# Row maxima of attention unit 0 computed inside the last QKV token block

## The diff under test

In the last token block of QKV the order becomes K, V, Q. There the K stack and the query stack of unit 0 are loaded into the space of a token-block buffer that is no longer read, the 64 turns of unit 0 are spread between the matmuls of seven Q tiles (positions 2 to 8), in three PSUM banks that are free by then, and the maxima are transposed and stored to the query stack during the last Q tile. Attention begins with the transposed scores of unit 0. All 64 turns of unit 1 now run inside unit 0, six to a step from its third step on, followed by the first 12 of unit 2. The V head and the query stack of unit 1 are the first loads of attention. Some small buffers of the down stage move into the same shared space, and its gate row is held as two halves.

```diff
-        hT = [[sb(f"hT0_{n}", [P, FT, NB], F32R) for n in ("hi", "lo")], [i[1] for i in hT_1]]
+        hT = [[hT0_hi, sb("hT0_lo", [P, FT, NB], F32R)], [i[1] for i in hT_1]]
...
+        GH, SR = HQ // HKV, 3 * DH
+        NTURN = GH * BT * (T // NB)
+        ks0, qs0 = kq0[0:SR + 2, 0:T], kq0[0:SR + 2, T:2 * T].rearrange("p (h t) -> p h t", h=GH)
+        cmax0, rmax0 = sb("chunk_max0", [P, NTURN]), sb("row_max0", [P, GH * BT])
+        mT0 = [sb(f"max_T0_{n}", [GH * BT, P], F32R) for n in ("hi", "lo")]
...
+        TILES0 = range(MK, MT - 1)
+        TERM_N = FT * len(TERMS)
+
+        def sequence(b):
+
+            return list(range(MT)) if b < QB - 1 else list(range(MQ, MT)) + list(range(MQ))
+
+        def first_turns(p, i):
+
+            if p not in TILES0:
+                return range(0)
+            n, total = (p - MK) * TERM_N + i, len(TILES0) * TERM_N
+            return range(n * NTURN // total, (n + 1) * NTURN // total)
+
+        def turn0_bank(q):
+
+            return (tr[:, 0:NB], tr[:, NB:2 * NB], modp[:])[q % 3]
...
+            sp.wait_ge(v_acc, BT * (QB - 1))
+            sp.wait_ge(qk_stored[0], 32 * (MT * (QB - 1) // 2))
+            for r, n in enumerate((0, 0, 1)):
+                sp.dma_start(qs0[r * DH:(r + 1) * DH].bitcast(F32),
+                             q_dram[n].rearrange("(h d) t -> d h t", d=DH)[:, 0:GH, 0:NB].bitcast(F32)).then_inc(q0_loaded, 16)
+            sp.wait_ge(qk_stored[0], 32 * (MT * (QB - 1) // 2 + 1))
+            for r, n in enumerate((0, 1, 0)):
+                sp.dma_start(ks0[r * DH:(r + 1) * DH, :].bitcast(F32), k_dram[n, 0:DH, :].bitcast(F32)).then_inc(k0_loaded, 16)
+            sp.wait_ge(mT0_done, 1)
+            for n in range(2):
+                sp.dma_start(qs0[SR + n:SR + n + 1].bitcast(F32), mT0[n][:].bitcast(F32)).then_inc(m0_stored, 16)
+            sp.wait_ge(m0_stored, 32)
...
-                for m in range(MT):
+                for m, dst in enumerate(sequence(b)):
                     cc = b * MT + m
                     pool.wait_ge(qk_evac, cc + 1)
                     for n in range(2):
-                        pool.dma_start(qk_dst[m][n, :, b * NB:(b + 1) * NB].bitcast(F32),
+                        pool.dma_start(qk_dst[dst][n, :, b * NB:(b + 1) * NB].bitcast(F32),
...
+            def first_turn(q):
+                v.wait_ge(s0_ready, q + 1)
+                nc.vector.reduce_max(cmax0[:, q:q + 1], turn0_bank(q), AX.X).then_inc(s0_used, 1)
+
+            def first_row_max():
+                v.wait_ge(s0_used, NTURN)
+                nc.vector.reduce_max(rmax0[:], cmax0[:].rearrange("p (r k) -> p r k", k=T // NB), AX.X).then_inc(rmax0_done, 1)
+
+            def first_max_rows():
+                src = tr[0:GH * BT, 0:P]
+                v.wait_ge(mT0_ready, 1)
+                nc.vector.tensor_copy(mT0[0][:], src).then_inc(mT0_hi, 1)
+                v.wait_ge(mT0_hi, 1)
+                nc.vector.tensor_tensor(mT0[1][:], src, mT0[0][:].bitcast(F32), ALU.subtract).then_inc(mT0_done, 1)
...
+                    if b == QB - 1:
+                        if m == 0:
+                            v.wait_ge(v_acc, BT * (QB - 1))
+                            nc.vector.memset(ks0[SR:SR + 2, :].bitcast(F32), -1.0).then_inc(neg_rows, 1)
+                        for i in range(TERM_N):
+                            for q in first_turns(m, i):
+                                first_turn(q)
+                        if m == TILES0[-1]:
+                            first_row_max()
+                        if m == MT - 1:
+                            first_max_rows()
...
+            def first_turn(q):
+                h, qt, kc = q // 16, q // 4 % 4, q % 4
+                if q == 0:
+                    pe.wait_ge(q0_loaded, 48)
+                    pe.wait_ge(k0_loaded, 48)
+                    pe.wait_ge(aff_done, TT)
+                    pe.wait_ge(mod_done, NG)
+                if q >= 3:
+                    pe.wait_ge(s0_used, q - 2)
+                nc.tensor.matmul(turn0_bank(q), qs0[0:SR, h, qt * P:(qt + 1) * P], ks0[0:SR, kc * NB:(kc + 1) * NB],
+                                 start=True, stop=True).then_inc(s0_ready, 1)
+
+            def first_transpose():
+                pe.wait_ge(rmax0_done, 1)
+                nc.tensor.transpose(tr[0:GH * BT, 0:P], rmax0[:], ident[:]).then_inc(mT0_ready, 1)
+
...
+            for b in range(QB):
+                pe.wait_ge(h_split, BT * (b + 1))
+                for p, m in enumerate(sequence(b)):
+                    cc = b * MT + p
+                    if b == 0:
+                        pe.wait_ge(w_split, m + 1)
+                    if cc >= QKB:
+                        pe.wait_ge(qk_evac, cc - QKB + 1)
+                    for k in range(FT):
+                        for n, (a, z) in enumerate(TERMS):
+                            ins = nc.tensor.matmul(qkp[cc % QKB][:], w[a][:, m, k, :], hT[b % 2][z][:, k, :],
+                                                   start=(k == 0 and n == 0), stop=(k == FT - 1 and n == 2))
+                            if k == FT - 1 and n == 2:
+                                ins.then_inc(qk_acc, 1)
+                            if b == QB - 1:
+                                for q in first_turns(p, k * len(TERMS) + n):
+                                    first_turn(q)
+                                if p == MT - 1 and k == FT // 2 and n == 0:
+                                    first_transpose()
+                    if b == QB - 1 and p == MK - 1:
+                        values(b)
...
+                if b < QB - 1:
+                    values(b)
...
+    FIRST_TURNS, FIRST_LATE = 6, 12
...
-        ks = [sb(f"k_stack{i}", [SR + 2, T], F32R) for i in range(2)]
-        qs = [sb(f"q_stack{i}", [SR + 2, GH, NB], F32R) for i in range(4)]
+        ks = [kq0[0:SR + 2, 0:T], sb("k_stack1", [SR + 2, T], F32R)]
+        qs = [kq0[0:SR + 2, T:2 * T].rearrange("p (h t) -> p h t", h=GH)]
+        qs += [sb(f"q_stack{i}", [SR + 2, GH, NB], F32R) for i in range(1, 4)]
...
-        def turns(k):
-
-            if k + LEAD < KT:
-                return 1, range(PER * (k + LEAD), PER * (k + LEAD + 1))
-            return 2, range(PER * (k + LEAD - KT), PER * (k + LEAD - KT + 1))
+        def turns(u, k):
+
+            if is_first(u):
+                done = [min(max(0, FIRST_TURNS * i - FIRST_LATE), NTURN) for i in (k, k + 1)]
+                ahead = [(1, q) for q in range(*done)]
+            else:
+                ahead = [(1, q) for q in range(PER * (k + LEAD), PER * (k + LEAD + 1)) if q < NTURN]
+            ahead += [(2, q) for q in range(PER * (k + LEAD - KT), PER * (k + LEAD - KT + 1)) if q >= 0]
+            return [(n, q) for n, q in ahead if not beyond(u, n)]
...
-            load_k(0, 0)
-            for u in range(3):
+            sp.sem_inc(q_loaded[0], 48)
+            sp.sem_inc(k_loaded, 48)
+            sp.sem_inc(m_stored, 32)
+            load_v(0, 0)
+            for u in range(1, 3):
                 load_q(u, u // QB)
-            load_v(0, 0)
 
             for k in range(FT):
                 sp.dma_start(wo_raw[:, k, :], wo_t[k]).then_inc(wo_loaded, 16)
-
-            store_max(0, 0)
...
-            for i in range(2):
-                nc.vector.memset(ks[i][SR:SR + 2, :].bitcast(F32), -1.0)
+            nc.vector.memset(ks[1][SR:SR + 2, :].bitcast(F32), -1.0)
             nc.vector.memset(ones[:], 1.0).then_inc(const_done, 1)
-            v.sem_inc(sm_done, NSM)
+            v.sem_inc(sm_done, NSM + NT1)
+            v.sem_inc(rmax_done, 1)
+            v.sem_inc(mT_hi, 1)
             v.sem_inc(y_done, 2)
             v.sem_inc(y_stored, 16)
-            for q in range(NTURN):
-                turn(0, 0, q)
-            row_max(0, 0)
-            for q in range(PER * LEAD):
-                if q == TQ:
-                    max_rows(0, 0)
-                turn(1, 1, q)
             units(v, unit)
...
-                    n, ahead = turns(k)
-                    ahead = [] if beyond(u, n) else list(ahead)
+                    ahead = turns(u, k)
+                    places = [4]
 
                     def ahead_turn():
-                        for q in ahead[:1]:
+                        take = -(-len(ahead) // places[0])
+                        places[0] -= 1
+                        for n, q in ahead[:take]:
                             turn(u + n, (c + n) % BODY, g + (c % QB + n) // QB, q)
-                        del ahead[:1]
+                        del ahead[:take]
...
             pe.wait_ge(const_done, 1)
-            for q in range(NTURN):
-                turn(0, 0, 0, q)
-            for q in range(PER * LEAD):
-                if q == TQ:
-                    transpose_max(0, 0)
-                turn(1, 1, 0, q)
+            pe.sem_inc(sm_ready, NT1)
             units(pe, unit)
...
-        gate = sb("gate_b", [P, D])
-        work = sb("work", [P, 4, W])
+        gate = [sb("gate_b", [P, W]), small[:, (4 + NXB) * W:(5 + NXB) * W]]
```

(91 more changed lines are left out.)

## The computation

```python
mod = (_silu(L0_c) @ L0_wmod).reshape(L0_c.shape[0], 6, 1, -1)
h = _layernorm(x) * (1 + ca) + sa
q = (h @ Wq.T).reshape(b, t, h_kv, g, d).transpose(0, 2, 3, 1, 4)
k = (h @ Wk.T).reshape(b, t, h_kv, d).transpose(0, 2, 1, 3)
v = (h @ Wv.T).reshape(b, t, h_kv, d).transpose(0, 2, 1, 3)
att = softmax(einsum('bhgqd,bhkd->bhgqk', q, k) / sqrt(d))
y = einsum('bhgqk,bhkd->bhgqd', att, v)
x = x + ga * (y @ Wo.T + bo)
h = _layernorm(x) * (1 + cb) + sb
# gated feed-forward with ternary weights (1024 -> 2752 -> 1024) and int8 rounding of both results
x = x + gb * ffn(h)
```

## Where the time went without the edit

| what | value |
|---|---|
| time, median of 3 runs | 3687.77 us (3686.74 to 3688.77) |
| profiled execution | 3687.02 us, span 3685.4 us |
| TensorE busy | 3569.9 us (97%) |
| VectorE busy | 2231.8 us (61%) |
| ScalarE busy | 1593.8 us (43%) |
| GpSimd busy | 1631.5 us (44%) |
| store of a Q tile's low part to scratch, issue to landing, median | 4.3 us |
| load of a part of a query stack, issue to landing, median | 4.9 us |

### Its profile

The page is one execution under the profiler, slowest core; times in us unless marked ns, Lnnn a source line. Parts: engine busy times, 40 slices in busy tenths (PEclk is TensorE's granted clock), DMA queues, the critical chain, the costliest instruction groups (busy, mean ns, idle before and its releaser), DMA issues. The chain is left out here.

```text
span 3685.4 us, 47476 instructions
## 1 busy us (share of the span) xinstructions
PE 3569.9 (97%) x17964; PEld 2347.0 (64%) x17964; DVE 2231.8 (61%) x3725; ACT 1593.8 (43%) x2990; POOL 1631.5 (44%) x604
## 2 busy tenths in 40 slices
PE   6998999999999999999999989799999999999999
PEld 4777454554554545555455458688888888887787
DVE  6542877777777777777777458644444444443627
ACT  3210266666666666666666633222222222213544
POOL 1111388888888888888888830000000000000010
PEclk8999799999999999999999999899999999999999
DMA  6662211111011111101110025621111111113222
GB/s 227 196 189 89 78 36 30 33 27 39 24 28 36 30 33 25 41 22 27 39 27 16 9 95 181 203 61 28 29 40 29 28 29 28 28 41 116 84 70 83
DMA packets 177646, 227.82 MB, mean 62 GB/s; under 512 B 39680, under 2 KB 120832, under 8 KB 173632
## 3 DMA queue, kind: packets, MB, share of 16 engines
q1 hardware_dynamic: 156496, 154.69, 15.0%
q0 software_dynamic: 18672, 68.70, 5.8%
q10 hardware_dynamic: 2304, 2.10, 0.2%
HBM read 162.13 MB, written 62.78 MB: 61 GB/s over the span
## 5 line engine op out<-in xcount | busy, mean ns | idle before, releaser
L743 DVE TENSOR_REDUCE att_chunk_max<-att_scores 128x1 f32<-128x512 f32 x2048 | 1268.1, 681 | 426.7 <-PE att_scores L814 424.6
L724 ACT ACTIVATE att_exp<-att_scores_T 128x512 f32<-128x512 f32 x2048 | 1042.8, 603 | 588.8 <-PE att_scores_T L828 584.7
L680 POOL TENSOR_TENSOR att_exp_pair<-att_exp 128x2048 f32<-128x2048 f32 x256 | 1168.6, 4580 | 259.0 <-ACT att_exp L724 258.8
L814 PE MATMUL att_scores<-att_k_stack,att_q_stack 96*128 96x512 f32 x2048 | 873.8, 449 | 17.7 <-DMA att_q_stack<-q_scratch 13.8
L828 PE MATMUL att_scores_T<-att_q_stack,att_k_stack 98*128 98x512 f32 x2048 | 745.7, 402 | 3.2 <-ACT att_exp L724 3.1
L814 PEld LDWEIGHTS att_scores<-att_k_stack,att_q_stack 96*128 96x128 f32 x2048 | 392.1, 192 | 420.8 <-DVE att_chunk_max L743 205.9
L839 PE MATMUL att_y_acc<-att_exp,att_v_head 128*32 128x512 f32 x4096 | 494.1, 600 | 0.0
L828 PEld LDWEIGHTS att_scores_T<-att_q_stack,att_k_stack 98*128 98x128 f32 x2048 | 386.5, 189 | 150.8 <-ACT att_exp L724 60.9
L1201 POOL DMA_DIRECT2D inter_scratch<-gu_inter x84 | 45.2, 539 | 884.2 <-DVE gu_inter L1144 884.2
L698 POOL TENSOR_TENSOR att_exp_pair<-att_exp_pair 128x2048 f32<-128x2048 f32 x64 | 293.7, 4588 | 2.6
L1255 ACT ACTIVATE gu_magnitude<-gu_value 128x512 f32<-128x512 f32 x88 | 55.7, 633 | 516.7 <-DVE gu_value L1286 516.7
(11 more groups left out here) (190 smaller groups left out, 4847.6 us busy)
## 6 DMA issues: line engine op xcount, KB each, us to landing
att_q_stack<-q_scratch SPq DMA_DIRECT2D x96, 256.0 KB, 4.9
shared_raw<-in_wd_t POOLq DMA_DIRECT2D x34, 256.0 KB, 3.1
qkv_x_tile<-in_x SPq DMA_DIRECT2D x16, 512.0 KB, 4.5
q_scratch<-qkv_qk_out_hi POOLq DMA_DIRECT2D x32, 256.0 KB, 3.1
q_scratch<-qkv_qk_out_lo POOLq DMA_DIRECT2D x32, 256.0 KB, 4.3
qkv_wqkv_raw<-in_wmod POOLq DMA_DIRECT2D x8, 1024.0 KB, 7.4
qkv_wmod<-in_wmod POOLq DMA_DIRECT2D x8, 1024.0 KB, 7.8
y_scratch<-att_y_out SPq DMA_DIRECT2D x32, 256.0 KB, 2.3
```

Of the source, the lines that this page charges most:

```text
L680: nc.gpsimd.tensor_tensor(ps[PAIR_SLOT[j]][:], pr[2 * j % NP][:], pr[(2 * j + 1) % NP][:], ALU.add).then_inc(pair_done, 1)
L724: nc.scalar.activation(pr[k % NP][:, h * NB:(h + 1) * NB], stp[bank(u, c, GH * k + h)][:], ACT.Exp, scale=INV_SQRT_DH).then_inc(exp_done, 1)
L743: nc.vector.reduce_max(cmax[c % 2][:, q:q + 1], turn_buffer(u, c, q)[:], AX.X).then_inc(sm_done, steps_done(u, q))
L814: nc.tensor.matmul(turn_buffer(u, c, q)[:], qs[c % 4][0:SR, h, qt * P:(qt + 1) * P], ks[c // QB % 2][0:SR, kc * NB:(kc + 1) * NB], start=T ...
```

## Expected

VectorE, then a serial start, bound attention's head; TensorE bound the last QKV stretch. First exponential 34 us earlier, less 2.8 us for turns and about 4 us waiting, net 27 us: 3660 us, between 3652 and 3671.

## On the chip

The kernel needs nearly the same time, 0.37% less.

The changed kernel takes 3672.95 us (median of 8 runs, 3672.64 to 3677.45) against 3687.88 us for the kernel before (median of 8 runs): a ratio of 0.9963, 95% interval 0.9952 to 0.9973, so 15 us less. The profiled execution has a span of 3671.2 us, 14.2 us less than before.

The account below looks back on a forecast made before the run.

Parts of the forecast that it names:

- The 64 turns fit between the matmuls of QKV: Seven Q tiles ending QKV: VectorE's 48 us mostly keeps up with TensorE's 53 us; TensorE pays 14.7 us, stalls 1.5 us.
- The strongest way to a slower kernel: Seven tiles: stalls drop the clock to 0.50, matmuls take another 53 us, kernel near 3714 us; chance of slower 0.03.
- Attention would start 8.5 us after TensorE's end: QKV to attention: evacuation 1.4, two issues 1.1, landing 4.3 and the barrier make about 8.5 us, where it was 4.8.
- Unit 0 is bound by TensorE, so 12 more turns cost 2.8 us: Unit 0 of attention: TensorE sets its pace, so 12 more turns there give back 2.8 us.
- A wait of about 4 us for unit 1's late queries, at half clock: Unit 0 of attention: unit 1's queries start loading only with attention; the wait gives back about 4 us.

## Looking back

### Why the direction was right and the gain was half of what was forecast

The forecast was 3660 us, 27 us faster, with a range of 3652 to 3671 us; measured were 3672.95 us, just outside it and 15 us faster than the kernel before (3687.88 us). The kernel is faster because the 64 maxima of unit 0, 0.60 us each, no longer stand alone at the head of attention: the first exponential came 26.85 us earlier (391.97 us for 418.82). **What is missing has two main causes, and the forecast had priced neither: GpSimd's end-of-stage drain of 8.89 us, which the order K, V, Q puts on the path, and VectorE's 0.6 us for every turn added to a step of unit 0, which had been priced at TensorE's 0.23 us.**

1. *The 64 turns fit between the matmuls of QKV: right.* TensorE was to pay 64 x 0.23 = 14.7 us and 1.5 us of stalls and to end QKV at 373.7 us; it ended at 373.6 us, at full clock throughout. The strongest way to a slower kernel, a clock that falls between the turns, did not come.

2. *Attention would start 8.5 us after TensorE's end, where it had started 4.8 us after: wrong, and the first of the two large errors.* It started 15.3 us after, at 388.9 us. The forecast was the sum of the last Q tile's evacuation, the issue and landing of its stores, and the barrier; it had no term for a drain. In fact the barrier before already opened on GpSimd: its drain ran from 352.70 to 361.59 us, while the last V tile had landed at 359.7 us. With a Q tile stored last, landed at 379.1 us, all 8.89 us follow. With the last three Q tiles stored by ScalarE the drain was hidden, attention started 8.3 us earlier (380.57 us), and the kernel took 3663.35 us. With the order K, V, Q alone, in the kernel before, it took 3696.11 us, 9.6 us more than before. The drain adds 8.9 us, and the other terms came 2.1 us under their forecast, so this step is 6.8 us of the miss.

3. *Unit 0 is bound by TensorE, so 12 more turns cost 2.8 us: wrong, the second large error.* In the steps of unit 0 (a unit has 16, of four exponentials each) the maxima of VectorE run back to back, eight in 4.97 us of every two steps before and twelve in 7.37 us after, with the same 1.08 us between. Two more turns in a step cost 1.2 us, and nine such steps 10.8 us; a tenth, the third, adds its own 1.2 us. Steps 1 and 2, now without turns, gave back only 2.2 us, since the exponentials, 0.50 us each, set their pace. That is 9.9 us, 7.1 us over the forecast. With unit 1's maxima over half of the scores, and every matmul kept, steps 4 to 12 took 30.96 us instead of 37.91, and the kernel 3667.30 us. The step that failed is "bound by TensorE". A turn was priced at a matmul's distance, though the three banks that the turns share come free only at VectorE's pace. TensorE's busy share did not show this; its row by stretch in the changed kernel, in the middle of those steps, is (us; busy us of TensorE's matmuls, its weight loads, VectorE, ScalarE and GpSimd; clock; DMA share, GB/s):

```profile
412.20:446.80 34.60, 33.60 (x161) 15.67 (x160) 28.48 (x47) 17.60 (x32) 27.29 (x7) 1.00 0.09 17
```

TensorE shows 33.6 of 34.6 us busy, and yet steps 4 to 12 became 18% shorter when VectorE alone had less to do. The Trainium skill, "Perfetto Trace Analysis", section "Identifying the Most-Contended Engine", says that the matmul busy share is not a good measure of how close TensorE is to its limit. The trace agrees: 97% busy was not the limit here.

4. *A wait of about 4 us for unit 1's late queries, at half clock: the size was near, the cause mostly another.* The third step of unit 0 took 8.54 us where its kind takes 5.27, so 3.3 us more. With unit 1's turns reading queries that were already there it took 7.60 us, so the wait was 0.94 us of it. The other 2.3 us lie under the clock of 0.50 (1.2 GHz), which TensorE had from 378.8 us, in its 17.6 us pause, to 402.7 us; the 16 products with V in that step took 3.53 us where they take 1.92 at full clock. That the size came near is in part luck of this trace: the same wait was 2.2 us in the trace with the shorter maxima and 3.2 us in that with the stores on ScalarE, and the step took 10.33 and 10.54 us.

The sum closes: 27.2 us forecast, less 6.8 (attention's start) and 7.1 (turns), plus 0.7 (third step), is 14.0 us; the first exponential of unit 1 came 13.7 us earlier, and the kernel gained 15 us. In the traces, 1.4 us of gain lie at attention's end, where GpSimd's last sum ended 4.6 us after the last exponential and not 6.0 us after it. This went with the step of the last unit in which the clock fell to 0.50 (the third before, the fifth after); that it came of the change is not shown. The two costs were each taken out alone, never both in one kernel.

### What to carry to other kernels

Before reordering the last work of a stage, look up in the trace which engine opens the barrier behind it, sequencer instructions such as drains included; work that hides such a drain is not free to move. Let the last transfers of a stage be issued by an engine whose drain is short: here that was ScalarE, with 0.01 us. Price an operation that is added to a loop by the engine that hands its buffer back, and not by the engine that is shown busy all the time. The sign here was a group of back-to-back maxima on VectorE with the same idle time before each group.

### What the runs showed of the hardware

- GpSimd's drain at the end of a stage was long, and longer the more transfers GpSimd had issued in that stage: 8.89 us after 108, 8.39 us after 102 (three tiles' stores moved to ScalarE), 6.91 us after 84 (gate and up), 1.53 us after 18 (output projection), so 0.082 to 0.085 us for each. Only the step from 108 to 102 was an experiment; the other stages differ in more than the number. In QKV the drain began 0.2 us after GpSimd saw its last store landed (379.11 and 379.33 us), so transfers that had landed long before count as well. The down stage, with 36 or 37 transfers and a drain of 4.2 to 4.3 us, doesn't fit. In the attention stage, where GpSimd issues none, the drain runs beside its last sum and ends with it (2134.43 us for 2134.36 in the changed kernel). ScalarE's drain behind the six moved stores took 0.01 us.
- A maximum over 128x512 of PSUM cost VectorE 0.61 us back to back (12 in 7.37 us), and one over 128x256 0.37 us (6 in 2.23 us): more than half.
- In the last unit of attention the granted clock fell to 0.50 for 3.4 us at a time, in a stretch in which TensorE was busy for over 90%: once in the traces of both kernels, three times in that with the stores on ScalarE, never in that with the shorter maxima. Each fall cost 1.6 us. Traces of single executions differ by this with no change in the kernel's last unit.
